# Softplus as one activation pass, and the carried state columns copied by VectorE

## What was changed

ACT no longer takes |z|, relu(z), exp(-|z|) and log(1 + .): one pass writes z with its bias from PSUM into `dt_sb`, and one Softplus pass, at the slots of the logarithm, works on it in place. For the first block Softplus reads PSUM itself, and DVE's two relu passes there go. POOL's sum of the two parts goes; its product with the input stays. The copy of the last column into `carry` moves from ACT, ahead of the decay that overwrites the bank, to DVE, between the unit's scan and its product. The semaphores `sp_abs`, `sp_exp` and `sp_parts` go.

```diff
--- before.py
+++ after.py
@@ -89,9 +89,6 @@
 A_SP = of((-16, -11, 14, 14),
     (-17, -12, 15, 17),
     (-17, -13, 17, 19))
-A_EXP = of((-11, 16),
-    (-12, 21),
-    (-11, 21))
 A_LN = of((-7, 24),
     (-8, 25),
     (-8, 25))
@@ -437,7 +434,6 @@
         xl_done0 = sem("xl_done0")
         low_ps = sem("low_ps"); low_sb = sem("low_sb")
         pre_ps = sem("pre_ps"); pre_free = sem("pre_free")
-        sp_abs = sem("sp_abs"); sp_exp = sem("sp_exp"); sp_parts = sem("sp_parts")
         dt_sum = sem("dt_sum"); dt_done = sem("dt_done")
         bc_dram = sem("bc_dram")
         bc_in = [sem(f"bc_in{n}") for n in range(NSB)]
@@ -625,11 +621,6 @@
                 act.wait_ge(dtb_in[slot], loaded)
                 if n >= RING:
                     act.wait_ge(prod_done, n - RING + 1)
-                    before = (n - RING) % UNITS
-                    if before < UPB:
-                        nc.scalar.activation(carry[:, before:before + 1], xr[:, n % RING, BLK - 1:BLK], ACT.Copy)\
-                            .then_inc(carry_done, 1)
-                        act.wait_ge(carry_done, (n - RING) // UNITS * UPB + before + 1)
                 k = (c * NQ + q) * NSB + nb
                 nc.scalar.activation(xr[:, n % RING, :], dtb[:, 0, slot, :], ACT.Exp,
                                      scale=a_neg[:, k:k + 1]).then_inc(a_done, 1)
@@ -728,7 +719,7 @@
                     act.wait_ge(bc_dram, 16 * (2 * b + j))
                 nc.scalar.activation(lbc[:, :], pz[0:RANK + 2 * NS, :], ACT.Copy).then_inc(low_sb, 1)
 
-            def softplus_parts(b, j, c):
+            def step_inputs(b, j, c):
                 k = 2 * j + c
                 act.wait_ge(pre_ps, 4 * b + k + 1)
                 if b or j:
@@ -736,18 +727,12 @@
                     for q in range(NQ):
                         slot, loaded = dtb_slot(b - (j == 0), 2 * (1 - j) + c, q)
                         act.wait_ge(dtb_in[slot], loaded)
-                nc.scalar.activation(dt_sb[:, c, :], pz[:, :], ACT.Abs, bias=cols[:, 0, c:c + 1]).then_inc(sp_abs, 1)
-                nc.scalar.activation(dtu[:, c, :], pz[:, :], ACT.Relu, bias=cols[:, 0, c:c + 1]).then_inc(pre_free, 1)
-
-            def softplus_exp(b, j):
+                nc.scalar.activation(dt_sb[:, c, :], pz[:, :], ACT.Identity, bias=cols[:, 0, c:c + 1]).then_inc(pre_free, 1)
+
+            def softplus(b, j):
                 for c in range(KC):
-                    act.wait_ge(sp_abs, 4 * b + 2 * j + c + 1)
-                    nc.scalar.activation(dt_sb[:, c, :], dt_sb[:, c, :], ACT.Exp, scale=-1.0).then_inc(sp_exp, 1)
-
-            def softplus_ln(b, j):
-                for c in range(KC):
-                    act.wait_ge(sp_exp, 4 * b + 2 * j + c + 1)
-                    nc.scalar.activation(dt_sb[:, c, :], dt_sb[:, c, :], ACT.Ln, bias=1.0).then_inc(sp_parts, 1)
+                    act.wait_ge(pre_free, 4 * b + 2 * j + c - 1)
+                    nc.scalar.activation(dt_sb[:, c, :], dt_sb[:, c, :], ACT.Softplus).then_inc(dt_sum, 1)
 
             def seed_y(b, k):
                 act.wait_ge(y_clear, 4 * b + k + 1)
@@ -842,9 +827,7 @@
             magnitudes0(1, 1)
             for c in range(KC):
                 act.wait_ge(pre_ps, c + 1)
-                nc.scalar.activation(dt_sb[:, c, :], xr[:, 1 + c, :], ACT.Abs, bias=cols[:, 0, c:c + 1]).then_inc(sp_abs, 1)
-            softplus_exp(0, 0)
-            softplus_ln(0, 0)
+                nc.scalar.activation(dt_sb[:, c, :], xr[:, 1 + c, :], ACT.Softplus, bias=cols[:, 0, c:c + 1]).then_inc(dt_sum, 1)
             magnitudes0(2, 0)
             magnitudes0(2, 1)
             act.wait_ge(w_raw1, 4 * 16)
@@ -852,7 +835,6 @@
             for n in range(3):
                 magnitudes1(n)
             act.wait_ge(setup_dve, 1)
-            act.wait_ge(pre_free, 2)
             for n in range(LEAD):
                 decay(n)
             seed_y(0, 0)
@@ -909,14 +891,12 @@
                     for b in due(n, A_PARTS0, p):
                         parts0(b, p // 2, p % 2)
                     for b in due(n, A_SP, p):
-                        softplus_parts(b, p // 2, p % 2)
+                        step_inputs(b, p // 2, p % 2)
                 for j in range(NJ):
                     for b in due(n, A_LOW, j):
                         low(b, j)
-                    for b in due(n, A_EXP, j):
-                        softplus_exp(b, j)
                     for b in due(n, A_LN, j):
-                        softplus_ln(b, j)
+                        softplus(b, j)
 
 
         @block.gpsimd
@@ -975,9 +955,6 @@
 
             def time_step(b, j, c):
                 k = 2 * j + c
-                pool.wait_ge(sp_parts, 4 * b + k + 1)
-                nc.gpsimd.tensor_tensor(out=dt_sb[:, c, :], in0=dt_sb[:, c, :], in1=dtu[:, c, :], op=ALU.add)\
-                    .then_inc(dt_sum, 1)
                 pool.wait_ge(dt_sum, 4 * b + k + 1)
                 nc.gpsimd.tensor_tensor(out=dtu[:, c, :], in0=dt_sb[:, c, :], in1=xs0[:, j, c, :], op=ALU.mult)\
                     .then_inc(dt_done, 1)
@@ -1063,7 +1040,6 @@
                                     X_UNDO, None, ALU.mult).then_inc(setup_pool, 1)
             low_part0(0, 0, 0)
             low_part0(0, 0, 1)
-            pool.wait_ge(pre_free, 2)
             time_step(0, 0, 0)
             time_step(0, 0, 1)
             for n in range(BLEAD):
@@ -1198,6 +1174,9 @@
                     dve.wait_ge(red_done, (n - PROD) // 4 + 1)
                 dve.wait_ge(bc_in[nb], 64 * b + 32 * j + 32)
                 dve.wait_ge(scan_done, n + 1)
+                if j == 0:
+
+                    nc.vector.tensor_copy(carry[:, u:u + 1], xr[:, n % RING, BLK - 1:BLK]).then_inc(carry_done, 1)
                 nc.vector.tensor_tensor(out=prod[:, n % PROD, :], in0=xr[:, n % RING, :], in1=bc[:, 1, nb, :],
                                         op=ALU.mult).then_inc(prod_done, 1)
 
@@ -1297,10 +1276,6 @@
             dve.wait_ge(first_xs, 1)
             nc.vector.tensor_scalar(xs0[:, 0, 1, :], px[:, :], X_SCALE, None, ALU.mult).then_inc(first_xs, 1)
             quantise0(0)
-            for c in range(KC):
-                dve.wait_ge(sp_abs, c + 1)
-                nc.vector.tensor_scalar(dtu[:, c, :], xr[:, 1 + c, :], cols[:, 0, c:c + 1], 0.0, ALU.add, ALU.max)\
-                    .then_inc(pre_free, 1)
             quantise0(1)
             quantise0(2)
             link(nc.vector.tensor_tensor(out=sdown[:, 0:1], in0=scale_sb[:, 0, 0:1], in1=scale_sb[:, 0, 1:2], op=ALU.mult))
@@ -1374,7 +1349,10 @@
                     elif what == "low":
                         pe.wait_ge(low_sb, 2 * m + k + 1)
                     elif what == "pre":
-                        pe.wait_ge(pre_free, 4 * m + k + 1)
+                        if m or k >= 2:
+                            pe.wait_ge(pre_free, 4 * m + k - 1)
+                        else:
+                            pe.wait_ge(dt_sum, k + 1)
                     elif what == "down":
                         pe.wait_ge(x2_done, 4 * m + k + 1)
                     elif what == "dens":
```

## The program it belongs to

```python
xn = _layernorm(x)                                    # x: (4, 1024, 256)
B = einsum('bsh,nh->bsn', xn, W_B); C = einsum('bsh,nh->bsn', xn, W_C)     # 16 states
dt = einsum('bsh,rh->bsr', xn, W_dt_in)               # rank 64
dt = softplus(einsum('bsr,hr->bsh', dt, W_dt_out) + b_dt_out)
a = exp(-exp(A_log) * dt[..., None]);  b = dt[..., None] * B
# over time:  state = a_t * state + b_t * u_t;   y_t = sum_n c_t * state + D * u_t
x = x + y + ternary_ffn0(xn)
x = x + linear_attention(layernorm(x)) + ternary_ffn1(layernorm(x))
```

## Baseline

| | |
|---|---|
| time, median of 3 runs | 784.89 us (782.34 to 785.0) |
| profiled execution | 783.38 us, its span 781.8 us |
| PE busy | 679.9 us, 87% |
| DVE busy | 640.1 us, 82% |
| ACT busy | 581.4 us, 74% |
| POOL busy | 586.5 us, 75% |
| chain of waits, by engine | PE 48%, ACT 19%, issue 12%, DVE 10%, POOL 9%, DMA 1% |
| first scan starts at | 36.40 us |
| ACT table loads at the logarithm's line | 8, 10.3 us |
| ACT table loads at the decay's line | 8, 10.3 us |

### Its profile

The page is one execution under the profiler, slowest core; times in us unless marked ns, Lnnn a source line. Parts: engine busy times, 40 slices in busy tenths (PEclk is TensorE's granted clock), DMA queues, the critical chain, the costliest instruction groups (busy, mean ns, idle before and its releaser), DMA issues.

```text
span 781.8 us, 11044 instructions
## 1 busy us (share of the span) xinstructions
PE 679.9 (87%) x3066; PEld 296.4 (38%) x3066; DVE 640.1 (82%) x836; ACT 581.4 (74%) x1289; POOL 586.5 (75%) x539
## 2 busy tenths in 40 slices
PE   4437559688979899999989999999899999898998
PEld 2111113224424444435424454334335543353573
DVE  3999798999888988889989998889899999972131
ACT  4775676698999965788999875898999747665630
POOL 2577698999879895797979896888988985943231
PEclk9997568889999999999999999999999999999999
DMA  9742246144424250536342524335141615000001
GB/s 323 194 135 59 80 106 137 30 137 104 111 47 111 58 140 19 127 90 150 79 93 74 132 57 92 102 92 151 28 112 55 162 30 132 15 13 1 1 1 54
DMA packets 40770, 71.04 MB, mean 91 GB/s; under 512 B 3907, under 2 KB 10374, under 8 KB 40710
## 3 DMA queue, kind: packets, MB, share of 16 engines
q1 hardware_dynamic: 38406, 66.15, 33.9%
q10 hardware_dynamic: 2304, 4.20, 1.4%
HBM read 32.06 MB, written 4.72 MB: 47 GB/s over the span
## 4 chain that ended last, share of the span: by engine, by line
PE 48%; ACT 19%; issue 12%; DVE 10%; POOL 9%; DMA 1%; ACTq 0%; DVEq 0%; SPq 0%; POOLq 0%
PE pa L1410 13%; POOL b_ring L995 5%; DVE xr L1187 4%; PE y L1492 4%; PE pz L1511 3%; PE px L1624 3%; PE px L1547 3%; PE pz L1507 2%; PE px L1620 2%; PE px L1544 2%; PE pz L1565 2%; ACT junk L686 2%; ACT xr L634 2%; DVE prod L1201 2%; PE px L1597 1%
## 5 line engine op out<-in xcount | busy, mean ns | idle before, releaser
L995 POOL TENSOR_TENSOR b_ring<-dtb,bc 128x512 f32<-128x512 f32 x256 | 323.9, 1280 | 39.3 <-DVE xr L1187 28.5
L634 ACT ACTIVATE xr<-dtb,small 128x512 f32<-128x512 f32 x256 | 176.4, 691 | 38.7 <-DVE prod L1201 29.9
L1187 DVE TENSOR_TENSOR_SCAN xr<-xr,carry,b_ring 128x512 f32<-128x512 f32 x128 | 163.9, 1281 | 13.1 <-ACT xr L634 12.9
L1187 DVE TENSOR_TENSOR_SCAN xr<-xr,b_ring 128x512 f32<-128x512 f32 x128 | 156.6, 1224 | 20.9 <-ACT xr L634 14.6
L1201 DVE TENSOR_TENSOR prod<-xr,bc 128x512 f32<-128x512 f32 x256 | 172.5, 674 | 0.8 <-PE y L1492 0.7
L1410 PE MATMUL pa<-wide,q_w 128*128 128x512 f16 (+1 forms) x384 | 98.1, 388 | 9.4 <-ACT th L668 3.1
L1014 POOL TENSOR_TENSOR hid_raw<-th,hid_raw 128x512 f16<-128x512 f32 (+1 forms) x48 | 55.4, 1157 | 42.2 <-ACT hid_raw L672 42.1
L1492 PE MATMUL y<-prod,small 128*32 128x512 f32 x512 | 74.6, 657 | 6.1 <-DVE prod L1201 6.1
L1410 PE MATMUL pa<-xh,q_up 128*128 128x512 f16 x128 | 51.9, 405 | 25.9 <-DVE th L1207 23.3
L1008 POOL TENSOR_TENSOR hid<-th,hid 128x512 f16<-128x512 f32 x48 | 55.6, 1159 | 23.6 <-ACT hid L659 23.6
L1221 DVE SCALAR_TENSOR_TENSOR th<-th,pa 128x512 f32<-128x512 f32 (+1 forms) x48 | 32.6, 679 | 39.8 <-ACT th L668 20.3
(11 more groups left out here) (199 smaller groups left out, 1254.2 us busy)
## 6 DMA issues: line engine op xcount, KB each, us to landing
bc<-bc_scratch SPq DMA_DIRECT2D x64, 256.0 KB, 3.1
dtb<-dt_sb SPq DMA_DIRECT2D x64, 256.0 KB, 4.3
dtb<-dtu SPq DMA_DIRECT2D x64, 256.0 KB, 4.8
xtok<-in_x_tok SPq DMA_DIRECT2D x8, 512.0 KB, 5.7
xc<-in_x_cm SPq DMA_DIRECT2D x8, 512.0 KB, 6.4
out_cm<-xc ACTq DMA_DIRECT2D x16, 256.0 KB, 2.1
wide<-in_w SPq DMA_DIRECT2D x2, 704.0 KB, 12.0
hid_raw<-in_w_up SPq DMA_DIRECT2D x1, 1024.0 KB, 7.8
```

What stands on the lines that cost most here:

```text
L634: nc.scalar.activation(xr[:, n % RING, :], dtb[:, 0, slot, :], ACT.Exp, scale=a_neg[:, k:k + 1]).then_inc(a_done, 1)
L995: nc.gpsimd.tensor_tensor(out=b_ring[:, n % BRING, :], in0=dtb[:, 1, slot, :], in1=bc[:, 0, nb, :], op=ALU.mult).then_inc(b_done, 1)
L1187: nc.vector.tensor_tensor_scan(out=bank, data0=bank, data1=b_ring[:, n % BRING, :], initial=carry[:, v:v + 1] if j else 0.0, op0=ALU.mult, ...
```

## Expected

The prediction took PE and DVE as full where the change acts, with PE's few idle microseconds nearly all that could be won there. Sum: 784.9 - 2.4 (start) - 3 (steady part) = 779.5 us, range 771 to 787.

## On the chip

The kernel now needs 1.2% less time.

| | median | ratio to the kernel before, 95% interval |
|---|---|---|
| before | 784.17 us (782.34 to 785.0, 4 runs) | |
| after | 773.89 us (773.34 to 776.36, 4 runs) | 0.9879 [0.9856, 0.9901] |

The change wins 10.3 us, 1.2%. From the page of the kernel after: the busy time of each engine, and the chain of waits by engine.

The account below looks back on a forecast made before the run.

Parts of the forecast that it names:

- What Softplus costs: Time step on ACT: Softplus was taken to cost what the logarithm did and need the same table loads.
- The copy on DVE: 128 one-column copies added to DVE, charged 0.07 to 0.15 us each, 9 to 19 us in all.
- The other side of the trade: Carry copies removed from ACT: 128 of 163 ns, counted as 20.9 us.
- The rival: Copies between scan and product on DVE delay products, later scans and PE's reductions: 789 us; slower by over 0.5% had 0.15.
- What ACT loses: Copies 20.9 us, exponentials 9.1 and Relu passes 9.6 removed from ACT; 40 of its 581 us.
- The start: Ahead of the first scan: ACT gives back some 2.5 us, so the scan comes about 2.4 us sooner than 36.40.
- The steady part: Steady part of the kernel: at most 10 us won, PE takes most of the rest away, 3 us kept.
- The upper bound of 10 us: Most the steady part could win, from ACT's 19% of the chain of waits and 40 of 581 us lost.

## Afterwards

### Why the prediction was right in its direction and half in its size

The forecast was 779.5 us, 5.4 us won; measured were 773.89 us, 10.3 us won. The main cause of the measured outcome is the work that the change takes off ACT and POOL between the scans, and it has two parts, each shown by a kernel with it alone. The carry copy's move from ACT to DVE, alone, won 4.4 us (778.62 us, ratio 0.9942). The new time step, alone, won 7.4 us (775.62 us, ratio 0.9909); which of its passes carries this is not told apart. The granted clock is no rival: its mean over the span was 0.932 to 0.958 in the four executions after, and 0.936 to 0.964 in eleven of the kernel before.

**What Softplus costs.** The prediction took it to cost a logarithm and to keep the table loads. That was right: 621 ns a pass, and 16 loads of 1283 ns around it. The Trainium skill, "ScalarE: Activation LUTs", section "What ACT_TABLE_LOAD costs", gives about 1283 ns for the load and about 1380 ns more for a drain at each switch. The trace agrees with the first and shows nothing of the second: in the kernel after, a decay started at 100.63 us and took 0.69, the load ran from 101.33 for 1.28 us, and Softplus started at 102.63.

**The copy on DVE.** It was charged 0.07 to 0.15 us each, 9 to 19 us on an engine called full. It costs 0.05 to 0.07 us each, since the product behind it starts 0.05 us after it, while it runs: with the copy moved alone DVE was busy for 648.5 us against 640.1, 8.4 us for 128 copies. The other side of the trade was counted at the copy's 163 ns, but the decay behind it waited until it was done, so ACT gave back 0.20 us in each of 128 units. The rival, that copies between scan and product would delay the products and end at 789 us, fell: the move alone made the kernel faster.

**What ACT loses.** It was put at 40 us, the sum of the durations of the copies, exponentials and Relu passes; ACT's busy time fell by 35.1, since such passes overlap their neighbours: 14 Relu passes of 9.6 us, put back alone, added 6.6 us.

**The start.** The first scan was forecast 2.4 us sooner and came 3.05 us sooner, but by another way, so that the nearness is luck. ACT was to give back 2.5 us ahead of the magnitudes for DVE's third quantisation of weights. These ended only 1.6 us sooner (25.76 us against 27.32), since a table load of 1.28 us now stands ahead of them, at 22.13 us, which before came at 32.72, when ACT was waiting anyway. The quantisation's first long pass started 1.04 us sooner (27.90 against 28.94); the other 2.0 us came from that pass and the one behind it, which took 1.29 and 1.28 us instead of 2.28 and 2.29. POOL ran its sum and product beside them before and was idle until 29.64 us after, and the prediction had no term for that; that POOL was what slowed them is not shown by a run. That the start is won to the end and adds to the rest was wrong: with the old time step in the first block, and all else changed, the kernel took 774.13 us (0.9885), the same within the measurement.

**The steady part: the step that failed.** The prediction allowed at most 10 us for everything behind the first scan, by ACT's share of the chain, and kept 3, "PE takes most of the rest away". With the old time step in the first block and everything else changed it was 8.9 us (783.05 to 774.13), three times as much. The term was lowered to 3 on the ground that PE and DVE were 91% to 98% busy in one stretch of 90 us, from 420 to 510. Other stretches had room: from 240 to 420 us, at the full clock both times, PE had 9.9 us idle and DVE 19.9, and the change left 7.4 and 17.3. The chain ran through ACT for 19% of the span before, and for 13% after the change. In one stretch of some 6 us the chain went through ACT's list with the copies among it, and with the copy moved it lay on PE's matmuls; but the move alone, which won 4.4 us, left ACT's share at 18%, so the share does not measure what the relief is worth. The upper bound of 10 us, from the share of the chain, was nearer than the discounted figure; that it was so near is not explained by the runs.

**What does not add.** The two parts win 4.4 and 7.4 us alone and 10.3 together, which is within the noise of a plain sum. Inside the time step the medians do not add: with the carry copy on DVE in all of them, the new first block with ACT's and POOL's passes put back behind it took 774.67 us, the lighter passes behind the old first block 774.13 us, and both 773.89 us, where the copy's move alone took 778.62. The first of these is the least firm, as its executions took 771.75 to 778.31 us. POOL's 21.1 us of sums were worth nothing that could be measured beside the rest: with a POOL pass put in again the kernel took 771.86 us. Beside the old first block the same pass came with 776.82 us against 774.13, so there it may be worth something. Why the start and the passes replace each other is open. With the passes gone, a start that was 3.37 us ahead was 0.20 us ahead by unit 12, some 71 us into the kernel; in the first 150 us PE's granted clock is low in parts, and differs between executions of one kernel as between kernels, so that the traces do not tell the two apart there.

### What to carry to other kernels

A small instruction costs what it holds up, not what it lasts: the same one-column copy cost ACT 0.20 us ahead of an instruction that waits for it, its 0.16 us and the wait, and DVE 0.05 us ahead of one that does not wait, the distance to the next start. Where the chain of waits passes through an engine that is only 74% busy, relief of that engine can pay even between two engines that look full in one stretch, so look at every stretch and not at the fullest one before discounting. Test the parts of a change both ways, each alone and each left out: parts that can be left out singly without loss may still carry the gain between them.

### What the runs showed of the hardware that was not expected

Back-to-back instructions on DVE overlap more than the 0.07 us between the starts of two one-column instructions suggested: a 128x512 product starts 0.05 us after a 128x1 copy of 0.15 us from PSUM.

The granted clock of PE in the first 200 us varies. From 150 to 180 us it was 0.89 in the kernel before and 0.72 with the carry copy alone, in the one execution of each that was profiled, and the second lost 2.9 us against the first between 120 and 197 us; that the clock is the cause of this is not shown. The clock varies between executions of one kernel too: the mean over the span of the kernel before was 0.936 to 0.964. A 128x512 f16 matmul took 0.38 us where the granted clock was full and 0.63 us where it was half.

Two DVE passes over 128x2048 took 2.28 and 2.29 us while POOL was working and 1.28 to 1.29 us while it was not. Others beside a busy POOL took the short time (22.64 us, 1.32 us long, in the kernel after), so when the two get in each other's way is open.
